# First layer of a four-layer transformer: loading and attention in one block, and most of a bias row's work behind the last sums

### What is the reference?

```python
x = L0_attn_x                                        # (2, 1024, 128) float32
x = _layernorm(x + _L0_attn_ref(x, Wq, bq, Wk, bk, Wv, bv, Wo, bo))
x = _layernorm(x + _L0_ffn_ref(x, W_exp, b_exp, up_weights, up_bias, down_weights, W_con, b_con, down_bias))
x = _layernorm(x + _L1_attn_ref(x, ...))             # rotary embedding, distance biases
...
def _L0_attn_ref(...):                               # 16 heads of 8, segments of 64 tokens
    out = _attn(q, k, v)                             # softmax inside the segment
    kd, vd = k[:, :, :, dil_idx, :], v[:, :, :, dil_idx, :]    # every 4th token
    for off in (1, 2):
        for sign in (-1, 1):                         # the four neighbour segments, each its own softmax
            cross = _attn(q, kd[:, nc], vd[:, nc])
            out = out + where(valid, cross * 0.25, 0.0)
    return out @ Wo + bo
def _L0_ffn_ref(...):
    h = x @ W_exp + b_exp                            # 128 -> 512
    h = butterfly(h, up_weights, 512)                # 9 stages of 2x2 mixes
    h = gelu(h + up_bias)
    h = butterfly(h, down_weights, 512)
    return h @ W_con + b_con + down_bias
```

### What does the change do?

The loading block goes away and its work moves into the attention block: x comes in four parts, two of them first, and is turned into banks that are free then. The jobs are split into those ahead of a step's sums over values and those behind, and spread over the steps; the first ones get banks of their own. Four of the bias row's 18 parts stay ahead of the steps, fourteen go behind the sums of the last step (U is 16). The loads of the feed-forward's biases move into the attention block, the norm of the last group moves into the feed-forward block, and the distance table is made from one integer per partition.

```diff
-            load_x(k, tables, loads)
-            l0_attention(k, w, mats, tables)
-        l0_ffn(k, mats)
+            l0_attention(k, w, mats, tables, norm)
+        l0_ffn(k, mats, norm)
...
-    jobs_at[-1] = [(kind, 0) for kind in ("K0", "K1", "Q")]
-    jobs_at[0], jobs_at[1], jobs_at[2] = [("V0", 0)], [("V1", 0), ("K0", 1)], [("K1", 1), ("Q", 1)]
-    jobs_at[3] = [("V0", 1), ("V1", 1)]
+    early[-1] = [("Q", 0), ("K0", 0), ("K1", 0)]
+    later[0] = [("V0", 0), ("V1", 0)]
+    later[1] = [("K0", 1), ("K1", 1), ("Q", 1)]
+    early[3] = [("V0", 1)]
+    for tg in range(1, NG):
+        if tg < NG - 1:
+            early[R * tg], later[R * tg] = [("Q", tg + 1)], [("K1", tg + 1)]
+            early[R * tg + 1] = [("K0", tg + 1)]
+            early[R * tg + 3] = [("V0", tg + 1)]
+        later[R * tg + 1] = [("V1", tg)]
     for tg in range(NG):
...
+        later[R * tg + R + LAG].append(("Y", tg))
...
+    bank_names = {("Q", 0): "turned0", ("K1", 0): "turned1", ("V1", 0): "out", ("K1", 1): "turned1", ("Q", 1): "turned0"}
+    bank_name = lambda job: bank_names.get(job, "jobs")
...
+    row_parts = {-1: range(0, 4), U: range(4, mats.PARTS)}
...
         @block.sync
         def _(sp):
+            load_x(0)
+            load_x(1)
+            w.load(sp)
+            tables.load(sp)
+            w.load_values(sp)
+            load_x(2)
+            load_x(3)
+            mats.load_row(sp, k.dram)
+            w.load_out(sp)
+            mats.load_up(sp, k.dram)
+            tables.load_weights(sp)
+            mats.load_bias(sp, k.dram)
+            mats.load_down(sp, k.dram)
             mats.join_row(sp)
-            mats.load_down(sp, k.dram)
...
+            pe.wait_ge(made, 3)
+            turn_x(0)
+            turn_x(1)
...
+            for kind, tg in early[-1]:
                 job(kind, tg)
             for m in range(STEPS + 1):
...
+                if m == 0:
+                    turn_x(2)
+                    pe.wait_ge(act_took, done_by["Q", 0])
+                    turn_x(3)
+                    pe.wait_ge(w.v_loaded, 32)
+                for kind, tg in early[m]:
+                    job(kind, tg)
...
-                for kind, tg in jobs_at[m]:
+                for kind, tg in later[m]:
                     job(kind, tg)
...
-            norm.tensor(pe, NG - 1)
...
-            for n in row_parts[-1]:
-                mats.row_ready(dve, n)
-                mats.row_part(v_, row, n)
+            tables.angles(dve)
+            bias_row(-1)
+            dve.wait_ge(w.v_loaded, 32)
...
-                if m == 0:
-                    for n in row_parts[0]:
-                        mats.row_ready(dve, n)
-                        mats.row_part(v_, row, n)
+                bias_row(m)
+                if m == U:
                     row.wait()
-                if m == U:
                     for g in range(NG - 1):
                         norm.vector_scale(dve, own, g)
-            norm.vector_scale(dve, own, NG - 1)
-            dve.wait_ge(norm.xn_ready, NG)
+            dve.wait_ge(norm.xn_ready, NG - 1)
+            dve.wait_ge(norm.var_ready, NG)
...
+            take_x(0)
+            take_x(1)
+            act.wait_ge(bq_ready, 1)
+            for kind, tg in early[-1]:
+                take(kind, tg)
+            take_x(2)
+            take_x(3)
+            tables.distances(act)
+            tables.sines(act)
...
             rise(1)
+            pe.wait_ge(bias_ready, 1)
+            first.tensor(pe, NG - 1)
             fall(0)
             rise(2)
             fall(1)
-            pe.wait_ge(bias_ready, 1)
-            norm.tensor(pe, 0)
+            pe.wait_ge(first.xT_ready, NG)
             rise(3)
             fall(2)
+            norm.tensor(pe, 0)
+            pe.wait_ge(down_ready, 1)
+            fall(3)
             norm.tensor(pe, 1)
-            fall(3)
             norm.tensor(pe, 2)
             norm.tensor(pe, 3)
...
+            first.vector_scale(dve, own, NG - 1)
             dve.wait_ge(down_turned, 1)
```

More of the change, by code:

```diff
@@ L175, in xcol @@
     return (g // 2) * XB + PAD + (g % 2) * 512
[L180 to L232, removed]
 L0_HEADS, L0_D, SEG, DIL = 16, 8, 64, 4
@@ L323, in __init__ @@
         self.own, self.own_row = k.sem("f0_mats_own", ctx), k.sem("f0_row_own", ctx)
+        self.bias_y, self.up_bias = k.res[:, 0, 0:2 * C].rearrange("p (i c) -> p i c", c=C), k.res[:, 1, 0:L0_HID // P]
+        self.bias_loaded = k.sem("f0_bias_loaded", ctx)
     def load_up(self, sp, d):
@@ L332, in load_up, with load_bias @@
                          ).then_inc(self.up_loaded[i], 16)
+    def load_bias(self, sp, d):
+        sp.dma_start(self.up_bias, d["L0_up_bias"]).then_inc(self.bias_loaded, 16)
+        for i in range(2):
+            sp.dma_start(self.bias_y[:, i, :], d["L0_y_bias"][i, :].partition_broadcast(P)).then_inc(self.bias_loaded, 16)
     def load_row(self, sp, d):
@@ L416, in __init__, with load_values, load_out @@
         self.loaded, self.out_loaded = k.sem("l0_w_loaded", ctx), k.sem("l0_wo_loaded", ctx)
+        self.v_loaded = k.sem("l0_wv_loaded", ctx)
     def load(self, sp):
         d = self.d
-        for out, src in ((self.wk, d["L0_attn_Wk"]), (self.wq, d["L0_attn_Wq"]), (self.wv, d["L0_attn_Wv"]),
-                         (self.bqk, d["L0_bqk"]), (self.row_mask, d["L0_row_mask"]),
-                         (self.bv, d["L0_bv"].partition_broadcast(P))):
+        for out, src in ((self.bqk, d["L0_bqk"]), (self.row_mask, d["L0_row_mask"]), (self.wq, d["L0_attn_Wq"]),
+                         (self.wk, d["L0_attn_Wk"])):
             sp.dma_start(out[:, :], src).then_inc(self.loaded, 16)
+    def load_values(self, sp):
+        d = self.d
+        sp.dma_start(self.wv[:, :], d["L0_attn_Wv"]).then_inc(self.v_loaded, 16)
+        sp.dma_start(self.bv[:, :], d["L0_bv"].partition_broadcast(P)).then_inc(self.v_loaded, 16)
+    def load_out(self, sp):
+        d = self.d
         sp.dma_start(self.bo[:, 0, :], d["L0_bo"].partition_broadcast(P)).then_inc(self.out_loaded, 16)
@@ L432, in l0, with l0_attention @@
         mats = Butterflies(k, ctx)
+        norm = TokenNorm(k, ctx, "l0n")
         with ExitStack() as c2:
             w = L0Weights(k, c2)
[L436 to L440, removed]
-            load_x(k, tables, loads)
-            l0_attention(k, w, mats, tables)
-        l0_ffn(k, mats)
-def l0_attention(k, w, mats, tables):
+            l0_attention(k, w, mats, tables, norm)
+        l0_ffn(k, mats, norm)
+def l0_attention(k, w, mats, tables, norm):
     nc = k.nc
@@ L453, in l0_attention @@
     STEPS = U + LAG
-    jobs_at = {m: [] for m in range(-1, STEPS + 1)}
-    jobs_at[-1] = [(kind, 0) for kind in ("K0", "K1", "Q")]
-    jobs_at[0], jobs_at[1], jobs_at[2] = [("V0", 0)], [("V1", 0), ("K0", 1)], [("K1", 1), ("Q", 1)]
-    jobs_at[3] = [("V0", 1), ("V1", 1)]
-    for tg in range(NG):
[L460 to L465, removed]
+    early, later = ({m: [] for m in range(-1, STEPS + 1)} for _ in range(2))
+    early[-1] = [("Q", 0), ("K0", 0), ("K1", 0)]
[8 more added lines that the diff above has]
+        later[R * tg + 1] = [("V1", tg)]
+    for tg in range(NG):
+        later[R * tg + R + LAG].append(("Y", tg))
+    jobs_at = {m: early[m] + later[m] for m in early}
     jobs = [job for m in range(-1, STEPS + 1) for job in jobs_at[m]]
     number = {job: n for n, job in enumerate(jobs)}
+    bank_names = {("Q", 0): "turned0", ("K1", 0): "turned1", ("V1", 0): "out", ("K1", 1): "turned1", ("Q", 1): "turned0"}
+    bank_name = lambda job: bank_names.get(job, "jobs")
+    before = {}
+    for job in jobs:
+        same = [j for j in jobs[:number[job]] if bank_name(j) == bank_name(job)]
+        before[job] = same[-1] if same else None
+    row_parts = {-1: range(0, 4), U: range(4, mats.PARTS)}
     of_act = lambda job: job[0][0] in "KQ"
@@ L472, in l0_attention @@
         done_by[job] = sum(R if j[0] == "Q" else 1 for j in mine)
+    turned_free = max(done_by["K1", 1], done_by["Q", 1])
     with ExitStack() as ctx:
@@ L491, in l0_attention @@
         bq_ready, x_biased, own_norm = sem("bq_ready"), sem("x_biased"), sem("own_norm")
-        norm = TokenNorm(k, ctx, "l0n")
+        x_loaded = [sem(f"x_loaded{i}") for i in range(3)]
+        made, zeroed = sem("ident_made"), sem("xT_zeroed")
+        x_turned, x_taken = sem("x_turned"), sem("x_taken")
+        tables.work_space(ctx)
         block = ctx.enter_context(nc.Block())
         o_bank, t_bank = k.ps_out[0], k.ps_turned
-        bank_of = lambda kind, tg: t_bank[("K1", "Q").index(kind)] if tg == 0 and kind in ("K1", "Q") else k.ps_out[1]
+        banks = {"turned0": t_bank[0], "turned1": t_bank[1], "out": o_bank, "jobs": k.ps_out[1]}
+        bank_of = lambda kind, tg: banks[bank_name((kind, tg))]
+        x_bank = [k.ps_all[:, 0:512], k.ps_all[:, 512:1024], o_bank, t_bank[0]]
         scores = k.ps_all[:, :]
@@ L518, in _, with load_x @@
         def _(sp):
+            def load_x(g):
```

(128 more changed lines are left out.)

1 line of the change is left out of this document (removed).

### What did one profiled run look like?

How to read it: one execution, slowest core, us unless ns; L and a number is a source line. 1 busy time by engine, 2 the same in 40 slices (tenths; PEclk the granted TensorE clock), 3 DMA queues, 4 the chain that set the end, 5 groups by cost and what they waited for, 6 DMA issues and landing times. The chain is left out here.

```text
span 2782.4 us, 52841 instructions
## 1 busy us (share of the span) xinstructions
PE 2514.1 (90%) x20724; PEld 1505.2 (54%) x20724; DVE 1809.0 (65%) x3335; ACT 1538.6 (55%) x2923; POOL 1254.9 (45%) x1640
## 2 busy tenths in 40 slices
PE   5777699999999999899799779998978999999998
PEld 3565377777777777666566523333532222236776
DVE  8784476776776766678378456665457888853333
ACT  3454366666666666566466446565224677664443
POOL 4573366766666666465055046664162333320000
PEclk9987699999999999999999979999987999999999
DMA  4000200100100110031011031010014000000000
GB/s 149 32 2 3 69 23 23 24 23 19 28 23 19 24 27 17 8 83 40 6 36 40 6 123 35 31 35 5 1 40 139 23 26 26 26 1 1 5 4 8
DMA packets 54298, 87.29 MB, mean 31 GB/s; under 512 B 18106, under 2 KB 24250, under 8 KB 52899
## 3 DMA queue, kind: packets, MB, share of 16 engines
q1 hardware_dynamic: 54052, 83.91, 10.4%
HBM read 46.32 MB, written 7.34 MB: 19 GB/s over the span
## 5 line engine op out<-in xcount | busy, mean ns | idle before, releaser
L1240 POOL TENSOR_TENSOR l_probs<-l_probs,l_row_inv 128x1024 f32<-128x1024 f32 x256 | 481.6, 1901 | 289.8 <-DVE l_row_inv L1351 289.8
L2462 DVE TENSOR_REDUCE l_lowest<-bank 128x1 f32<-128x1024 f32 (+7 forms) x512 | 486.9, 984 | 155.0 <-PE bank L2374 81.3
L2537 ACT ACTIVATE l_probs_T<-bank 128x512 f32<-128x512 f32 (+3 forms) x896 | 439.7, 555 | 267.5 <-PE bank L2392 264.1
L1363 DVE CUSTOM_DVE_ANT_0 l_probs<-bank,l_neg_bias 128x1024 f32<-128x1024 f32 x256 | 303.3, 1222 | 200.7 <-PE bank L1270 200.5
L1434 ACT COPY l_probsT<-bank 128x512 f32<-128x512 f32 x256 | 149.9, 586 | 298.0 <-PE bank L1287 298.0
L1424 ACT ACTIVATE l_probs<-l_probs,l_neg_max 128x1024 f32<-128x1024 f32 x256 | 292.6, 1146 | 13.1 <-DVE l_neg_max L1363 9.5
L2371 PE MATMUL bank<-l_k_rows,l_q_rows 72*128 72x512 bf16 (+2 forms) x896 | 270.2, 374 | 27.1 <-DMA l_q_rows<-l_parts_q 21.1
L2392 PE MATMUL bank<-l_q_rows,l_k_rows 120*128 120x512 bf16 (+3 forms) x896 | 261.0, 360 | 21.6 <-POOL l_q_rows L2297 18.7
L1287 PEld LDWEIGHTS bank<-ident,l_probs 128*128 128x128 f32 x2048 | 220.3, 141 | 102.3 <-POOL l_probs L1240 87.9
L1270 PE MATMUL bank<-l_k,l_q 64*128 64x512 f32 x1024 | 259.4, 626 | 10.4 <-DVEq L48 6.0
L2409 PE MATMUL bank<-l_probs_T,l_v_pair 128*32 128x512 f32 (+3 forms) x1792 | 251.3, 561 | 11.3 <-issue 4.3
(11 more groups left out here) (363 smaller groups left out, 4115.4 us busy)
## 6 DMA issues: line engine op xcount, KB each, us to landing
l_rot_across<-l_rot SPq DMA_DIRECT2D x256, 64.0 KB, 2.0
l_k_rows<-l_parts_k SPq DMA_DIRECT2D x64, 144.0 KB
l_q_rows<-l_parts_q SPq DMA_DIRECT2D x192, 48.0 KB
f1l_v_skewed<-f1l_v SPq DMA_DIRECT2D x64, 130.0 KB, 2.3
f_coef<-in_L_up_weights SPq DMA_DIRECT2D x3, 1536.0 KB, 12.5
f_coef<-in_L_down_weights SPq DMA_DIRECT2D x9, 512.0 KB, 3.9
f_w<-in_L_w SPq DMA_DIRECT2D x2, 2304.0 KB, 16.4
l_parts_q<-l_parts SPq DMA_DIRECT2D x4, 768.0 KB, 4.2
```

What stands on the lines that cost most here:

```text
L1240: nc.gpsimd.tensor_tensor(p, p, rinv[:, u:u + 1].broadcast_to([P, L]), ALU.mult).then_inc(p_full.sem, 1)
L1363: nc.vector.tensor_tensor_reduce(probs[:, n % RING, j, :], slots[j][:, :], nbias[:, odd, j, c0:c0 + L], 1.0, HUGE, ALU.add, ALU.min, nmax[ ...
L2462: v_.tensor_reduce(low[:, j, 0, qt:qt + 1], s_slot[place["scores", p, n] % 2][:, 0:seen(qt)], AX.X, ALU.min).then_inc(s_free, 1)
L2537: nc.scalar.activation(pT[:, slot_of(t - 1, n), c0:c1], ring[bank][:, c0 - half * 512:512], ACT.Exp, scale=-1.0).then_inc(e_full, 1)
```

### How fast was the old version?

| What | us |
|---|---|
| Time, median of 3 | 2777.63 |
| The profiled execution's own time | 2784.16 |
| Its span in the trace | 2782.4 |
| TensorE busy | 2514.1 |
| VectorE busy | 1809.0 |
| ScalarE busy | 1538.6 |
| GpSimd busy | 1254.9 |

### What did the forecast say?

In the first layer no engine was taken as saturated; order sets the time. From 2777.6 us, 39 gained by the last sums, 12 lost in the tail and 5 gained towards the feed-forward gave about 2746 us, range 2733 to 2764.

### Did it help?

Run time went down by 1.8%.

The changed kernel took 2729.28 us (median of 4 runs, 2725.74 to 2732.08), the kernel before 2777.7 us (median of 4): ratio 0.9824, 95% interval 0.9807 to 0.9841, so it is faster by 48.4 us, 1.76%.

The account below looks back on a forecast made before the run.

Parts of the forecast that it names:

- the early steps: First layer's attention, steps 0 to 4: first maxima near 18 to 20 us, step 4 near 62 to 66, 26 to 30 earlier.
- the feed-forward: Passage to the feed-forward loses the last group's norm and bias loads, and its stalls get shorter: 5 us gained.
- The group boundaries: Attention steps where one bank is handed on between projections: two should shrink to about 11 us, 5 to 6 each.
- The tail: Fourteen row parts between the last sums and the norms before the last output projection: 12 us lost.
- The way to slower: Early projections and values hold the attention steps, only 10 us gained; row work afterwards costs 18: about 2786 us; slower 0.03.

### Why was the prediction right in its direction and too small?

Measured: 48.4 us faster, 2729.28 us, where 32 us and 2746 were forecast. Main cause: the order of the projections on TensorE, with the banks that the first of them got. With the old order and the one bank put back alone the kernel took 2756.43 us, against 2729.28 for the changed one: 27 us by the times, 24 by the ratios to the kernel before, half of the gain or more. Two terms of the sum were too small, the early steps and the feed-forward.

Rows of the kernel before that both terms needed. VectorE's maxima of steps 2 and 3, with the wait for TensorE ahead of them:

```profile
61.06 1.23 DVE L670 TENSOR_REDUCE l_gmax<-bank 128x16 f32<-128x1024 f32 x1 [4.92 <-PE bank L605]
...
73.93 1.23 DVE L670 TENSOR_REDUCE l_gmax<-bank 128x16 f32<-128x1024 f32 x1 [4.91 <-PE bank L605]
```

TensorE in the feed-forward (L286 turns normalized tokens, L833 is the rise to 512 columns, L843 the fall back to 128):

```profile
259.87 3.73 PE L843 MATMUL bank<-f_w_down,f_hid 128*128 128x128 f32 x32
267.23 0.63 PE L286 MATMUL bank<-ident,x_tok 128*128 128x128 f32 x4 [3.63 <-DVE x_tok L276]
267.69 5.29 PE L833 MATMUL bank<-xT,f_up 128*128 128x512 f32 x8
272.82 3.73 PE L843 MATMUL bank<-f_w_down,f_hid 128*128 128x128 f32 x32
280.09 1.11 PE L286 MATMUL bank<-ident,x_tok 128*128 128x128 f32 x4 [3.54 <-DVE x_tok L276]
281.00 5.90 PE L843 MATMUL bank<-f_w_down,f_hid 128*128 128x128 f32 x32
```

- *The early steps, the first term that was mis-sized.* The prediction put the maxima of step 4 near 62 to 66 us, with the first maxima near 18 to 20, and from that a gain of 39 us at the last sums. The first maxima came at 21.10, later than that, since the last row stages still ran beside GpSimd. But step 4 came at 53.15 and the last sums' gain was 49.8. So steps 0 to 4, from 56.05 us, were to get shorter by 10 to 12; they got shorter by 24.0, to 32.05. The one reason given, one values job instead of two ahead of step 4, is good for step 3 alone, which lost 9.8 us (18.38 to 8.55). The failed step is that the three steps ahead of it were left as they were: step 0 lost 4.4 us (11.32 to 6.90), as six parts of the bias row no longer stand in it, and steps 1 and 2 lost 5.6 and 4.2 (13.48 to 7.88 and 12.87 to 8.72), with the waits above, 4.92 us gone and 4.91 us down to 0.77.
- *What made the early steps shorter.* The same changed kernel with the old job order and one bank took 6.90, 13.52, 10.79 and 18.42 us for the four steps, 49.63 in sum against 32.05, though it began no later: the waits for one bank held TensorE's list, with the scores of later steps in it. The new order with one bank took 38.05 us for them, so the extra banks are 6.0 us of this by the traces; in that kernel's time, ratio 0.9829 against 0.9824, they don't show. The durations of the trace before, which the prediction went by, were slow ones too: in the changed kernel the values of group 0 took 6.4 us (18.01 to 24.37), 9.7 before in two pieces of 4.87, and keys and queries of group 1 took 4.5 us, 7.7 before. Unused products that fill some of TensorE's waits in the kernel before brought step 4 forward by 4.6 us: the pace counts, but on the part where it was tried it is less than the order.
- *The group boundaries.* Forecast to shrink to about 11 us; they took 10.07 and 10.06 us, where they had taken 16.62 and 17.96. That is 14.5 us instead of the 10 to 12 forecast, but the other steps between step 4 and step 15 became longer by 3.8 in sum, which was not forecast. The net of 10.6 us fits by luck.
- *The tail.* Forecast as 12 us lost behind the last weighting, by small stages 12, memory 4, top stages 6 and norms 4; measured 12.2, 2.5, 6.1 and 3.8, and 10.5 us lost. This step held, and the contention with GpSimd was in it. The row in front costs more: with it back ahead of the steps the last weighting ended 18.5 us later, though the projection then followed 9.2 us sooner.
- *The feed-forward, the second mis-sized term.* The prediction gave 5 us for the moved norm, the early bias loads and shorter stalls together; from the start of the last output projection to the second layer's first projection 16.3 us went (62.52 to 46.27). Of these 4.0 lie ahead of the second fall's start, close to the forecast, and 12.3 behind it, for which the 5 us left next to nothing. The rows above show what lay there: two norms stood ahead of products that were ready, 3.6 us each, and the products behind the waits took 5.29 instead of 3.60 and 5.90 instead of 3.73 us. With the old order of TensorE in the feed-forward put back alone the kernel took 2741.59 us, 12 us more. So the failed step is the price of these two waits and of the pace after them.
- *The way to slower.* It assumed that the early work, in order and at the slow pace, would hold the steps so that only 10 us are gained, and that the tail costs 18. The steps gained 49.8 and the tail cost 10.5. TensorE ran nearly without a gap from 6.33 to 24.37 us, and its pace rose at about 19. It was slow again for the scores of step 1 (2.01 us at 25.88), but VectorE waited only 0.98 us for them.

The one block in the change's name is the smallest part: with job order, bias row and feed-forward order all put back, 6 us of the gain were left (2773.2 us, ratio 0.9978).

The span of the traces differs by 54.1 us and the times by 48.4, and the terms read from the traces, 49.8 less 10.5 plus 16.3, make 55.6. The execution that was profiled before the change lay 6.5 us above its median, and thirteen further runs of that kernel went from 2774.25 to 2784.87 us. Which of the terms holds the excess is not known.

### What carries over to other kernels?

An engine that works through its list in order makes every wait a wait for all that stands behind: put a job into a bank that is handed on only where that bank has long been emptied, and give the first ones banks that are still free. When a wait of TensorE goes, count the products behind it at both paces: here two waits of 3.6 us cost 3.9 us more after they had ended. Small row work on VectorE cost 9 us where GpSimd and TensorE were still at the last step's work, and 18 in front of a loop that waited for VectorE.

### What did the runs show of the hardware?

TensorE has two paces, and the waits of 3.5 to 7.6 us told here were followed by the slow one. The 64 score products took 2.01 or 1.21 us, and in a stretch with a granted clock of 0.50 (56 to 67 us of the kernel before with filled waits, behind a gap of 5.66 us) they took 2.01. These are the levels of 1.2 and 2.4 GHz. The Trainium skill, "TensorE: Matmul & The Clock Gate", section "Part 1: The HAM clock gate (the "warmup" mystery)", says that the array starts at half rate and that activity releases it; the runs agree: the score products of step 1 took 2.01 us at 41.04 in the kernel before, behind a wait of 7.61 us, and 1.21 us at 40.97 where unused products had filled most of that wait.

The granted clock must be read with durations: in the kernel before it reads 1.00 from 0 to 74 us, though the score products at 26.62 and 41.04 took 2.01 us each, as they do at 0.50. In kernels whose work was alike up to there, the rise came at different times: the first score products took 2.01 us at 14.17 in the changed kernel and 1.21 us at 13.52 in the one that differs from it only in the feed-forward. Turning the tokens of two groups, eight products of 128 by 128, took 1.97 us at 16.11 in the changed kernel and 1.09 us at 13.71 in the one with the old job order.

Small operations of VectorE with two inputs in SBUF, the chip's working memory, end with GpSimd's whole operations when they run beside them: in the changed kernel's tail two products of 8 by 64 took 0.35 us with GpSimd idle and 1.35 to 3.75 us beside it. Those of 2.57 and 3.75 us ended at 169.11 and 174.25, right behind GpSimd's operations that ended at 169.04 and 174.17. The Trainium skill, "SBUF — State Buffer", section "Who interferes with whom", says that such an operation contends with a GpSimd operation that reads SBUF; the trace agrees with these numbers.
